# Neighbour weights applied to the rows before aggregation, and a regrouped dispatch

### Which function is being tuned?

```python
z = _layernorm(x)
agg = segment_sum(z[src], dst); deg = segment_sum(1, dst)
gnn = relu(z @ W_self + (agg / max(deg, 1)) @ W_neigh + b)
x = x + gnn + linear_attention(z)
xn = normalise(x) * gamma + beta            # per row
top2 = top_k(xn @ Wr + br, 2)               # 8 experts, softmax of the two
x = x + sum over the two of weight * expert(xn)
```

### What was edited?

Before the rows are stored to `ztab`, each pair is transposed on TensorE, copied by ScalarE, multiplied by `W_neigh`, copied again, and then stored; the aggregation gathers these products. In `spread` the transposes, copies and products with `W_neigh` go away and VectorE reads the sums from SBUF. The groups there become 4, 7, 7 and 7 tiles (from 6, 8, 8 and 3), with three buffers of scattered rows in place of two. VectorE, ScalarE and TensorE each take the next group's combination, normalisation and logits ahead of the routing of the present group.

```diff
+        wneigh_in, zT_full, zT_ready, zw_full, zw_ready = (sem(n) for n in ("wneigh_in", "zT_full", "zT_ready", "zw_full", "zw_ready"))
+        zw, zT, psZ = gain, [xs[:, j, :, :].rearrange("p r d -> p (r d)") for j in range(2)], [psT, psC]
...
+                sp.dma_start(K.wneigh[:, :, :], I["Wneigh"].rearrange("(c p) n -> p c n", p=P)).then_inc(wneigh_in, 16)
...
-                for g, (a, b) in enumerate(Z_GROUPS):
-                    if g < Z_ACT:
-                        sp.wait_ge(z_act, g + 1)
-                    else:
-                        sp.wait_ge(z_dve, g - Z_ACT + 1)
-                    sp.dma_start(z_rows[:, 2 * a:2 * b, :], acc[:, 2 * a:2 * b, 0:D]).then_inc(z_stored, 16)
+                for a, b in Z_GROUPS:
+                    sp.wait_ge(zw_ready, b)
+                    sp.dma_start(z_rows[:, 2 * a:2 * b, :], zw[:, 2 * a:2 * b, :]).then_inc(z_stored, 16)
...
+                def z_turned(p):
+                    act.wait_ge(zT_full, p + 1)
+                    if p >= 2:
+                        act.wait_ge(zw_full, p - 1)
+                    nc.scalar.activation(zT[p % 2], psZ[p % 2][:, :], ACT.Identity).then_inc(zT_ready, 1)
+
+                def z_weighted(p):
+                    act.wait_ge(zw_full, p + 1)
+                    nc.scalar.activation(pair(zw, p).rearrange("p t d -> p (t d)"), psU[p % 2][:, :], ACT.Identity).then_inc(zw_ready, 1)
...
-                        z_rows(2)
                     if i + 1 < NP:
                         results(i)
+                for p in range(NP):
+                    if p == Z_GROUPS[1][0]:
+                        z_rows(2)
+                    z_turned(p)
+                    if p > 0:
+                        z_weighted(p - 1)
+                z_weighted(NP - 1)
...
+                def z_transposes(p):
+                    g = next(k for k, (a, b) in enumerate(Z_GROUPS) if a <= p < b)
+                    if g < Z_ACT:
+                        pe.wait_ge(z_act, g + 1)
+                    else:
+                        pe.wait_ge(z_dve, g - Z_ACT + 1)
+                    if p >= 2:
+                        pe.wait_ge(zT_ready, p - 1)
+                    for c in range(C):
+                        for r in range(2):
+                            last = nc.tensor.transpose(psZ[p % 2][:, (2 * c + r) * P:(2 * c + r + 1) * P],
+                                                       acc[:, 2 * p + r, c * P:(c + 1) * P], K.ident[:, :])
+                    last.then_inc(zT_full, 1)
+
+                def z_weighted(p):
+                    pe.wait_ge(zT_ready, p + 1)
+                    if p >= 2:
+                        pe.wait_ge(zw_ready, p - 1)
+                    for r in range(2):
+                        for c in range(C):
+                            last = nc.tensor.matmul(psU[p % 2][:, r * D:(r + 1) * D], zT[p % 2][:, (2 * c + r) * P:(2 * c + r + 1) * P],
+                                                    K.wneigh[:, c, :], start=(c == 0), stop=(c == C - 1))
+                    last.then_inc(zw_full, 1)
+                pe.wait_ge(wneigh_in, 16)
+                for p in range(NP):
+                    z_transposes(p)
+                    if p > 0:
+                        z_weighted(p - 1)
+                z_weighted(NP - 1)
...
-    GROUPS = [(0, 6), (6, 14), (14, 22), (22, TN)]
-    GMAX, HEAD = 8, 3
+    GROUPS = [(0, 4), (4, 11), (11, 18), (18, TN)]
+    GMAX, NX = 7, 3
...
-                        dve.wait_ge(g_full, t + 1)
-                        nc.vector.scalar_tensor_tensor(G[:, t, :], psG[t % 3][:, 0:D], rdeg[:, t:t + 1], G[:, t, :], ALU.mult, ALU.add).then_inc(g_ready, 1)
+                        nc.vector.scalar_tensor_tensor(G[:, t, :], K.agg[:, t, :], rdeg[:, t:t + 1], G[:, t, :], ALU.mult, ALU.add).then_inc(g_ready, 1)
...
                 combined(list(range(*GROUPS[0])))
                 normalised(0)
+                dve.wait_ge(loaded, 64)
                 for g in range(NG):
                     if g + 1 < NG:
-                        a, b = GROUPS[g + 1]
-                        cut = min(a + HEAD, b)
-                        combined(list(range(a, cut)))
+                        combined(list(range(*GROUPS[g + 1])))
+                        normalised(g + 1)
                     routed(g)
-                    if g + 1 < NG:
-                        if cut < b:
-                            combined(list(range(cut, b)))
-                        normalised(g + 1)
...
-                def turned(ts):
-                    for t in ts:
-                        act.wait_ge(yT_full, t + 1)
-                        if t >= 3:
-                            act.wait_ge(g_full, t - 2)
-                        nc.scalar.activation(yT[:, t % 3, :], psT[t % 2][:, 0:D], ACT.Identity).then_inc(yT_ready, 1)
+
 
                 def normal(g):
 
                     a, b = GROUPS[g]
                     act.wait_ge(normed, g + 1)
-                    if g >= 2:
-                        act.wait_ge(sent[g - 2], 16 * 2 * (GROUPS[g - 2][1] - GROUPS[g - 2][0]))
+                    if g >= NX:
+                        act.wait_ge(sent[g - NX], 16 * 2 * (GROUPS[g - NX][1] - GROUPS[g - NX][0]))
+
+                    def rows_of(t):
+                        nc.scalar.activation(xs[:, g % NX, t - a, 0:D], X[:, t, :], ACT.Identity, bias=shift[:, t:t + 1], scale=rstd[:, t:t + 1]).then_inc(xs_ready, 1)
+                    rows_of(a)
+                    rows_of(a + 1)
                     for t in range(a, b):
-                        nc.scalar.activation(xs[:, g % 2, t - a, 0:D], X[:, t, :], ACT.Identity, bias=shift[:, t:t + 1], scale=rstd[:, t:t + 1]).then_inc(xs_ready, 1)
-                    for t in range(a, b):
+                        if t + 2 < b:
+                            rows_of(t + 2)
                         act.wait_ge(xT_full, t + 1)
...
                 act.wait_ge(loaded, 64)
+                normal(0)
                 for g in range(NG):
-                    turned(SEGMENTS[3 * g])
-                    turned(SEGMENTS[3 * g + 1])
-                    normal(g)
-                    turned(SEGMENTS[3 * g + 2])
+                    if g + 1 < NG:
+                        normal(g + 1)
                     n = GROUPS[g][1] - GROUPS[g][0]
                     act.wait_ge(gap_ready, g + 1)
...
-                def transposes(t):
-                    if t >= 2:
-                        pe.wait_ge(yT_ready, t - 1)
-                    for c in range(C):
-                        last = nc.tensor.transpose(psT[t % 2][:, c * P:(c + 1) * P], K.agg[:, t, c * P:(c + 1) * P], K.ident[:, :])
-                    last.then_inc(yT_full, 1)
-
-                def neighbours(ts):
-                    for t in ts:
-                        if t + 1 < TN:
-                            transposes(t + 1)
-                        pe.wait_ge(yT_ready, t + 1)
-                        if t >= 3:
-                            pe.wait_ge(g_ready, t - 2)
-                        for c in range(C):
-                            last = nc.tensor.matmul(psG[t % 3][:, 0:D], yT[:, t % 3, c * P:(c + 1) * P], K.wneigh[:, c, :], start=(c == 0), stop=(c == C - 1))
-                        last.then_inc(g_full, 1)
...
-                pe.wait_ge(K.wneigh_loaded, 16)
                 pe.wait_ge(loaded, 64)
-                transposes(0)
+                logits(0)
                 for g in range(NG):
-                    neighbours(SEGMENTS[3 * g])
-                    neighbours(SEGMENTS[3 * g + 1])
-                    logits(g)
-                    neighbours(SEGMENTS[3 * g + 2])
+                    if g + 1 < NG:
+                        logits(g + 1)
                     ranks(g)
```

More of the change, by code:

```diff
@@ L130, in _ @@
                 sp.dma_start(bq[:, :], I["bq"]).then_inc(m_loaded, 16)
-                sp.dma_start(K.wneigh[:, :, :], I["Wneigh"].rearrange("(c p) n -> p c n", p=P)).then_inc(K.wneigh_loaded, 16)
                 sp.wait_ge(blank_set, 2)
@@ L1869, in spread @@
         X, G = K.X, K.G
-        rdeg, yT = sb("rdeg", [P, T]), sb("yT", [P, 3, D])
+        rdeg = sb("rdeg", [P, T])
         halves, mv, rstd, part, shift = sb("halves", [P, TN, 6]), sb("mv", [P, TN, 2]), sb("rstd", [P, TN]), sb("part", [P, TN]), sb("shift", [P, TN])
-        xs, xT = sb("xs", [P, 2, GMAX, SW]), sb("xT", [P, 2, C, P])
+        xs, xT = sb("xs", [P, NX, GMAX, SW]), sb("xT", [P, 2, C, P])
         wr, br, gamma, beta = sb("wr", [P, C, NE]), sb("br", [P, NE]), sb("gamma", [P, C]), sb("beta", [P, C])
@@ L1879, in spread @@
         past, expert, begin, warm = sb("past", [P, ST + 4, NE]), sb("expert", [P, ST + 4]), sb("begin", [P, ST + 4]), sb("warm", [P, 1])
-        psT = [ctx.enter_context(nc.psum_tensor(f"sp_psT{j}", [P, 512], fp32)) for j in range(2)]
-        psG = [ctx.enter_context(nc.psum_tensor(f"sp_psG{j}", [P, 512], fp32)) for j in range(3)]
         psX = [ctx.enter_context(nc.psum_tensor(f"sp_psX{j}", [P, 512], fp32)) for j in range(2)]
```

(58 more changed lines are left out.)

### What did one profiled run look like?

How to read it: one execution, slowest core, us unless ns; L and a number is a source line. 1 busy time by engine, 2 the same in 40 slices (tenths; PEclk the granted TensorE clock), 3 DMA queues, 4 the chain that set the end, 5 groups by cost and what they waited for, 6 DMA issues and landing times. The chain is left out here.

```text
span 1870.0 us, 22491 instructions
## 1 busy us (share of the span) xinstructions
PE 1409.4 (75%) x5784; PEld 1031.6 (55%) x5784; DVE 1103.8 (59%) x3163; ACT 921.9 (49%) x2173; POOL 972.3 (52%) x967
## 2 busy tenths in 40 slices
PE   4988788878878838999576766766754672999992
PEld 3645555555555527888455555544543562666661
DVE  4458889888888889667633333344443643455441
ACT  1557778777767736654444444344333341333330
POOL 2376777777777400000277777777775144233332
PEclk9998988888788779999788888898787765899997
DMA  3644444454444230000455555555554822333334
GB/s 116 150 130 127 144 147 138 145 147 135 140 132 134 83 130 1 1 38 1 163 163 159 154 162 160 152 163 160 153 162 119 307 90 68 57 61 60 58 61 91
DMA packets 128682, 222.67 MB, mean 119 GB/s; under 512 B 25377, under 2 KB 90149, under 8 KB 128109
## 3 DMA queue, kind: packets, MB, share of 16 engines
q0 software_dynamic: 50656, 125.37, 25.9%
q1 hardware_dynamic: 77900, 95.86, 15.8%
HBM read 168.44 MB, written 55.90 MB: 120 GB/s over the span
## 5 line engine op out<-in xcount | busy, mean ns | idle before, releaser
L147 POOL DMA_INDIRECT ag_rows<-ztab,src_s x416 | 393.7, 946 | 406.6 <-POOLq L485 280.1
L598 POOL DMA_INDIRECT ga_rows<-htab,src_s x416 | 431.5, 1037 | 187.7 <-issue 117.0
L318 PE MATMUL ag_psA<-ag_rows,ag_hot 128*128 128x256 f32 x832 | 260.0, 467 | 184.8 <-issue 116.1
L166 DVE TENSOR_TENSOR second<-second,ag_psA 128x256 f32 x416 | 175.2, 421 | 300.7 <-PE ag_psA L318 221.8
L318 PEld LDWEIGHTS ag_psA<-ag_rows,ag_hot 128*128 128x128 f32 x832 | 186.0, 233 | 247.1 <-issue 167.6
L1315 PE MATMUL ga_bank<-ga_rows,second 128*128 128x273 f32 x832 | 283.7, 477 | 2.7 <-DVE acc L815 2.4
L237 ACT ACTIVATE ag_off<-iota,base 128x128 f32<-128x128 f32 x416 | 132.6, 389 | 258.7 <-PE ag_psA L318 249.5
L1315 PEld LDWEIGHTS ga_bank<-ga_rows,second 128*128 128x128 f32 x832 | 176.5, 231 | 50.2 <-DVE acc L815 8.9
L815 DVE TENSOR_TENSOR acc<-acc,ga_bank 128x273 f32 x416 | 177.7, 427 | 34.9 <-PE ga_bank L1315 21.3
L383 POOL DMA_INDIRECT otab<-ex_y,ex_rows x56 | 87.4, 1561 | 188.3 <-DMA otab<-ex_y,ex_rows 151.6
L419 ACT ACTIVATE ex_xT<-ex_psX,ex_beta,ex_gamma 128x128 f32<-128x128 f32 x112 | 45.1, 453 | 187.8 <-PE ex_psX L441 187.8
(11 more groups left out here) (446 smaller groups left out, 2398.2 us busy)
## 6 DMA issues: line engine op xcount, KB each, us to landing
stab<-ag_blank SPq DMA_DIRECT2D x40, 662.5 KB
ga_rel<-dtab SPq DMA_DIRECT2D x26, 512.0 KB, 4.3
w<-in_f_W SPq DMA_DIRECT2D x2, 4096.0 KB, 19.7
ex_rows<-stab SPq DMA_DIRECT2D x56, 132.5 KB, 2.1
ga_rows<-htab,src_s POOLq DMA_INDIRECT x416
second<-ctab SPq DMA_DIRECT2D x208, 32.0 KB
ag_rows<-ztab,src_s POOLq DMA_INDIRECT x416, 2.8
htab<-acc SPq DMA_DIRECT2D x2, 1716.0 KB, 7.3
```

What stands on the lines that cost most here:

```text
L147: nc.gpsimd.indirect_dma_start(out=rows[:, st % R, k, :], out_offset=None, in_=ztab, in_offset=bass.IndirectOffsetOnAxis(ap=K.src_s[:, st ...
L166: nc.vector.tensor_tensor(K.agg[:, bass.ds(n, 1), :], K.agg[:, bass.ds(n, 1), :], psA[a % G][:, 0:D].unsqueeze(1), ALU.add).then_inc(added, 1)
L318: nc.tensor.matmul(psA[j][:, 0:D], hot[:, st % 2, j, :], rows[:, st % R, j, :], start=True, stop=True).then_inc(acc_full, 1)
L598: nc.gpsimd.indirect_dma_start(out=rows[:, b % U, k, 0:TW], out_offset=None, in_=htab, in_offset=bass.IndirectOffsetOnAxis(ap=K.src_s[:, b ...
```

### What were the times without the change?

| what | us |
|---|---|
| median of three runs | 1879.08 |
| the profiled execution | 1871.75 |
| its span in the trace | 1870.0 |
| PE busy | 1409.4 |
| DVE busy | 1103.8 |
| ACT busy | 921.9 |
| POOL busy | 972.3 |
| gathers of `ztab`, first to last start | 916.8 to 1436.0 |
| scatters into `stab`, first to last start | 1485.2 to 1578.7 |

### Faster or slower?

New time over old: 1.0061, so slower.

The changed kernel takes 1889.7 us, the median of 11 runs (1882.22 to 1894.38); the kernel before, run beside it, takes 1878.09 us (1871.71 to 1883.44, 11 runs). The ratio is 1.0061 with a 95% interval of 1.0042 to 1.0079: 11.5 us slower.

The account below looks back on a forecast made before the run. The end of the mixing stage, holding back the aggregation, and the dispatch up to its last scatter were taken to bound the kernel. 29 us lost less 10 gained made about 19 us slower: 1898 us, range 1887 to 1908.

Parts of the forecast that it names:

- The sign: Whole kernel: slower by over 0.2%, chance 0.92; within 0.2%, 0.03; faster by over 0.2%, 0.05.
- Both terms of the sum: End of the mixing stage 29 us later, last scatter of the dispatch 10 us back: about 19 us slower.
- The mixing end: End of the mixing stage: 13 unhidden pairs at 2.41 us, 31.3 us in all; last store issued 29 us later.
- The dispatch: Scatter stage: exponent and ranks behind the next group's normalisation hold slots back; last scatter near 1569 us, 10 us back.
- ScalarE's block for seven tiles: Dispatch, next group's normalisation: about 11 us, from two copies of 0.39 us a tile, two rows steps and handovers.
- The way to the other side: Dispatch: next group's work fills no wait, scatters run gapless from 1473 to 1537 us; 43 us back, 1865 us; faster: 0.05.

### Why was the prediction right, and where its sizes were off?

**The main cause.** The kernel is slower because the product with the neighbour weights moved from the dispatch to the end of the mixing stage, where all 13 pairs stand behind the feed-forward product in TensorE's order and the aggregation waits for the last of them. That put 26 us on the path: the first gather starts 35.9 us after the last feed-forward matmul instead of 9.9. The dispatch gives back only 12.5 us: its last scatter comes 130.2 us after the last gather instead of 142.7. Both halves were timed apart, beside 1877.94 us before. With the new mixing stage and the old dispatch (the product done twice) the kernel took 1904.02 us, 26.1 us more; with the old mixing stage and the new dispatch (the product left out) it took 1862.27 us, 15.7 us less. Together they make 10.4 us, near the 11.5 us measured for the whole change.

**The sign and the range held.** The forecast was 19 us slower, 1898 us, in a range of 1887 to 1908; measured were 11.5 us (7.9 to 14.8) and 1889.7 us. So 19 us was too much, and the time lies near the low end of the range. Both terms of the sum were off to the same side, so no two errors cancelled.

**The mixing end was forecast at 29 us and measured at 26.** The mechanism was as told: nothing hides the pairs of transposes and products, ScalarE's copies hide behind TensorE (but for 0.25 us at the first pair and the last copy), and ScalarE's scaling of six tiles of rows leaves 1.5 us of waiting (measured 1.51 us). The size of one step was off: a pair was priced at 2.41 us, four transposes (0.60 us) plus eight matmul records (1.81 us), both taken at their full durations. In the stream they overlap: the matmuls start 0.44 us after the start of the transposes (915.04 and 915.48 us), and the next transposes 1.73 us after that (917.21 us). So a pair took 2.17 us, 0.24 us less, and 13 times that is the 3 us. The Trainium skill (TensorE: Matmul & The Clock Gate, Part 4: PE-mode transpose) says that a transpose on TensorE lands in PSUM and has to be copied from there; the trace agrees, with a ScalarE copy of 0.60 us a pair, which TensorE doesn't wait for in the steady stream.

**The dispatch was forecast to give back 10 us and gave 12.5.** The forecast said that a group's exponent on ScalarE and its ranks on TensorE stand behind the next group's normalisation and hold the slots back. This is so: VectorE waited 18.3 us for exponents and 10.5 us for ranks, and with these two orders turned round the last scatter came 22.4 us sooner and the kernel took 1870.51 us, faster than before (ratio 0.995). The forecast had slots 44.5, 71.3, 98.0 and 105.5 us after the last gather; the scatters of the first three groups started at 43.3, 69.6 and 96.0 us, and the fourth group's followed the third's without a gap. So the forecast had the first slot 1.2 us too late and each of the two steps from group to group about 0.4 us too long (26.7 or 26.8 us, measured 26.3 and 26.4), 2 us in all. Within a step, ScalarE's block for seven tiles was priced at 11 us and took 9.6 us (1521.5 to 1531.1 us); the rest of the step was about 1 us longer than forecast, which nearly made up for it.

**The way to the other side didn't come.** The forecast named a dispatch whose scatters run without gaps after a first slot 37 us after the last gather, which would have given back 43 us. The measured dispatch has its first scatter at 43.3 us and then gaps of 16.1 and 8.6 us between groups. Only with the exponent and the ranks ahead of the next group does the first scatter come at 35.5 us and do the gaps shrink to 8.8 and 1.2 us, and even then the kernel is 7 us faster than before, not 13.

**What the forecast didn't ask.** It priced the new dispatch as a whole and didn't say what of the gain is the regrouping's (4, 7, 7 and 7 tiles, three buffers, the next group's work ahead). In the order that it has, the regrouping brings nothing: with the old groups and order, and only the multiplication taken out, the last scatter came 129.8 us after the last gather and the kernel took 1890.48 us, as with the regrouping. VectorE's 34.5 us of waiting for logits went away, but 18.3 us for exponents and the next group's 11 us of VectorE work came ahead of the present group's slots. With the exponent and the ranks put first, the same regrouping ended the dispatch 22 us sooner.

### What carries over to other kernels?

Work moved off one stage must be priced in the stage that receives it: here taking the product out shortened the dispatch by only 13 us, though TensorE's busy time there fell from 81 to 50 us, and it cost 26 us at the end of the mixing stage, where only some 5 us of VectorE's rows were left to run beside it. When a loop takes the next group's work ahead, put the short steps that another engine waits for (here an exponent of 0.2 us) ahead of the next group's long block on every engine's queue; else one wait only takes the place of another. Whether the 13 pairs would cost less spread through the feed-forward product wasn't tried; before the change TensorE was busy for 22.4 of that product's last 23.3 us (884.0 to 907.3 us), which leaves them little room there.

### What did the runs show of the hardware?

TensorE's granted clock fell in the dispatch when the multiplication left it. These windows of the kernel before and of the changed kernel cover the stretch from the first scatter (start and end, length, busy us and count of PE, PEld, DVE, ACT and POOL, granted clock, DMA share, GB/s). Before:

```profile
1485.20:1518.80 33.60, 24.14 (x114) 20.63 (x114) 17.74 (x75) 13.41 (x33) 11.83 (x12) 0.70 0.23 80
1518.80:1552.10 33.30, 19.87 (x92) 17.47 (x92) 17.74 (x76) 11.61 (x28) 15.68 (x16) 0.64 0.32 109
```

After:

```profile
1510.80:1534.00 23.20, 11.13 (x52) 10.08 (x52) 14.47 (x64) 8.87 (x22) 8.06 (x8) 0.50 0.40 138
1534.00:1558.00 24.00, 10.42 (x49) 9.19 (x48) 15.18 (x66) 8.86 (x22) 13.81 (x14) 0.50 0.34 117
```

With less work TensorE stays at 0.50 of full speed, its lower level of 1.2 GHz, from 1490 us to the end of the stage, and one matmul record of the ranks takes 388 ns (median) instead of 276. The fall goes with the product and not with the regrouping. With the old groups and the product out, a window after the first scatter shows 0.50 again and the ranks' record 388 ns; with the old dispatch, product included, behind the new mixing stage it shows 0.69:

```profile
1501.80:1535.00 33.20, 14.65 (x66) 13.23 (x66) 18.80 (x79) 10.46 (x25) 13.19 (x14) 0.50 0.39 145
...
1515.50:1549.00 33.50, 24.28 (x114) 20.71 (x114) 17.50 (x75) 13.41 (x33) 11.80 (x12) 0.69 0.24 81
```

The stage was 12.5 us shorter nonetheless. The Trainium skill (TensorE: Matmul & The Clock Gate, What's actually happening) says that a gate lets through half the clock pulses unless TensorE has been busy of late; the rows agree, 0.64 to 0.70 while the product runs, 0.50 without it.
